# A recommendation tower on one core: the sixth pair of tables is looked up by matmul for half the batch and gathered for the other half

## The diff under test

The pair (24, 25) gets 2 as its first tile. One-hot matrices, matmuls and the emptying of their banks then cover tiles 2 and 3 only for this pair (256 columns). Tiles 0 and 1 gather tables 24 and 25, which gives them 16 gathers and 17 vectors to transpose in five blocks (10 to 13, 14 to 17, 18 to 21, 22 to 25, and 26); tiles 2 and 3 keep 14 gathers and four blocks. The order of the steps is changed to fit: one more row block of tile 1 is put behind the fourth pair, and one row block of tile 2 instead of two behind the sixth.

```diff
-PAIRS = [((0, 1), 0), ((7, 10), 0), ((18, 19), 0), ((20, 21), 0), ((22, 23), 0), ((24, 25), 0)]
+PAIRS = [((0, 1), 0), ((7, 10), 0), ((18, 19), 0), ((20, 21), 0), ((22, 23), 0), ((24, 25), 2)]
...
-    after_pair = {0: rows[0][:1], 1: rows[0][1:3], 2: rows[0][3:] + rows[1][:1], 3: rows[1][1:2], 4: rows[1][2:],
-                  5: rows[2][:2]}
+    after_pair = {0: rows[0][:1], 1: rows[0][1:3], 2: rows[0][3:] + rows[1][:1], 3: rows[1][1:3], 4: rows[1][3:],
+                  5: rows[2][:1]}
...
-    steps += gram[0] + gram[1] + rows[2][2:] + gram[2] + rows[3][:2]
+    steps += gram[0] + gram[1] + rows[2][1:] + gram[2] + rows[3][:2]
```

## What the kernel has to compute

```python
e = jnp.stack([tbl_0[ids[:, 0]], ..., tbl_25[ids[:, 25]]], axis=1)      # (512, 26, 128)
all_vecs = jnp.concatenate([dense_proj[:, None, :], e], axis=1)         # (512, 27, 128)
interactions = jnp.einsum('bnd,bmd->bnm', all_vecs, all_vecs)
rows, cols = np.triu_indices(27, k=1)
z = jnp.concatenate([dense_proj, interactions[:, rows, cols]], axis=1)
h = jnp.concatenate([z, r_dense_proj], axis=1)
h = jnp.maximum(h @ W_top1 + b_top1, 0.0)                               # 512 wide
h = jnp.maximum(h @ W_top2 + b_top2, 0.0)                               # 256 wide
y = h @ W_top3                                                          # (512, 1)
```

## Where the time went without the edit

| what | value |
|---|---|
| time, median of 3 (lowest to highest) | 110.65 us (110.21 to 113.48) |
| profiled execution: time, span | 110.33 us, 108.5 us |
| PE busy | 94.8 us (87% of the span) |
| DVE busy | 63.4 us (58%) |
| POOL busy | 58.5 us (54%) |
| granted TensorE clock, all 40 slices | 9 of 9 tenths or more |
| gathers (L267) | 56, 57.7 us busy, 1031 ns each |
| pair matmuls with high and low (L424) | 96 of 396 ns and 96 of 391 ns |
| transposes of gathered vectors (L440) | 60 of 275 ns |

### Profiler output for the unedited kernel

One profiled execution on the slowest core, in us unless ns is written; L12 is line 12 of the kernel. 1 busy time (PEld: TensorE's weight loads), 2 busy tenths in 40 slices (PEclk: granted clock), 3 DMA queues, 4 the chain that ended last, 5 costly groups with the idle time before them and its releaser, 6 DMA issues.

```text
span 108.5 us, 2425 instructions
## 1 busy us (share of the span) xinstructions
PE 94.8 (87%) x1008; PEld 84.5 (78%) x1008; DVE 63.4 (58%) x99; ACT 40.3 (37%) x55; POOL 58.5 (54%) x63
## 2 busy tenths in 40 slices
PE   4963999999999999999994998953999799987972
PEld 4962888888888888888883996944999699976971
DVE  5087999999989999999705244250133232223131
ACT  3007703944945945926508334211301311200200
POOL 2067778777777777787776777777750000000000
PEclk9999999999999999999999999999999999999999
DMA  2999999977769579982111136744533002320000
GB/s 57 269 399 424 382 304 221 372 192 221 311 198 316 228 177 332 387 273 53 48 48 48 48 89 180 196 119 113 156 99 84 8 6 66 82 57 14 0 0 0
DMA packets 9044, 17.84 MB, mean 164 GB/s; under 512 B 4356, under 2 KB 5000, under 8 KB 9032
## 3 DMA queue, kind: packets, MB, share of 16 engines
q1 hardware_dynamic: 6952, 12.95, 37.0%
q0 software_dynamic: 1792, 3.67, 12.2%
q10 hardware_dynamic: 288, 1.05, 3.1%
HBM read 16.17 MB, written 1.49 MB: 163 GB/s over the span
## 4 chain that ended last, share of the span: by engine, by line
PE 77%; DMA 10%; ACT 4%; issue 3%; POOL 3%; DVE 1%; ACTq 0%
PE bank_ps L424 40%; PE bank_ps L482 13%; PE bank_ps L461 9%; PE bank_ps L498 7%; DMA raw<-hot_tables 6%; PE bank_ps L440 5%; DMA vecs<-tbl,idx 4%; POOL vecs L267 3%; PE bank_ps L508 2%; ACT XT L371 2%; ACT high L371 2%; DVE h2T L338 1%; ACTq L390 0%; DVE y L342 0%
## 5 line engine op out<-in xcount | busy, mean ns | idle before, releaser
L267 POOL DMA_INDIRECT vecs<-tbl,idx x56 | 57.7, 1031 | 21.3 <-issue 16.1
L327 DVE TENSOR_SCALAR hot<-hot_id,row 128x1024 fp32r<-128x1024 int32 x48 | 33.0, 756 | 2.8 <-DMA hot_id<-hot_ids 2.8
L424 PE MATMUL bank_ps<-hot,high 128*128 128x512 f32 x96 | 29.4, 396 | 2.5 <-ACT high L371 2.5
L424 PE MATMUL bank_ps<-hot,low 128*128 128x512 f32 x96 | 28.7, 391 | 0.0
L371 ACT ACTIVATE XT<-bank_ps 128x512 f32<-128x512 f32 (+1 forms) x24 | 20.3, 973 | 21.2 <-PE bank_ps L440 16.9
L424 PEld LDWEIGHTS bank_ps<-hot,high 128*128 128x128 f32 x96 | 17.6, 188 | 6.4 <-DVE hot L327 2.3
L424 PEld LDWEIGHTS bank_ps<-hot,low 128*128 128x128 f32 x96 | 18.0, 188 | 3.8
L461 PE MATMUL bank_ps<-XT 128*54 128x52 f32 x512 | 13.4, 213 | 2.9 <-ACT XT L371 2.2
L461 PEld LDWEIGHTS bank_ps<-XT 128*54 128x54 f32 x512 | 13.1, 130 | 3.5 <-issue 1.8
L334 DVE TENSOR_TENSOR low<-raw,high 128x1024 fp32r<-128x1024 f32 x12 | 14.1, 1219 | 1.3 <-ACT high L371 1.3
L371 ACT ACTIVATE high<-raw 128x1024 fp32r<-128x1024 f32 x12 | 12.4, 1089 | 6.7 <-DMA raw<-hot_tables 6.7
(11 more groups left out here) (22 smaller groups left out, 33.8 us busy)
## 6 DMA issues: line engine op xcount, KB each, us to landing
raw<-hot_tables SPq DMA_DIRECT2D x11, 512.0 KB, 7.2
hot_id<-hot_ids SPq DMA_DIRECT2D x5, 512.0 KB, 4.8
scratch<-GT SPq DMA_DIRECT2D x16, 91.0 KB
vecs<-tbl,idx POOLq DMA_INDIRECT x56, 4.3
w_sb<-w SPq DMA_DIRECT2D x1, 768.0 KB, 7.1
hot_id<-hot_ids ACTq DMA_DIRECT2D x1, 512.0 KB, 4.9
raw<-hot_tables ACTq DMA_DIRECT2D x1, 512.0 KB, 7.0
w1d_sb<-w SPq DMA_DIRECT2D x1, 512.0 KB, 10.8
```

The costliest lines, as they stand in the source:

```text
L267: pool.indirect_dma_start(vecs[:, t % 2, slot - BASE, :], None, tables[f], bass.IndirectOffsetOnAxis(ap=idx[:, t, f:f + 1], axis=0),).then ...
L327: dve.tensor_scalar(hot[:, c, :, first * P:], hot_id[:, i % 2, :, first * P:], row[:, c:c + 1], None, ALU.is_equal).then_inc(hot_set, 1)
L424: mm = nc.tensor.matmul(bank[PAIR_BANKS[i % 2][s]][:, first:, :].rearrange("p t b -> p (t b)"), part[:, i % 2, s, c, :], hot[:, c, s, firs ...
```

## A guess before measuring

The prediction took the kernel's second half to be bound by the gathers: 4.1 us at tile 3's second row block plus 0.8 us at the next, about 4.9, less 0.3, gave plus 4.6 and 115.2 us, range 113.5 to 116.7.

## On the chip

New time over old: 1.037, so slower.

The changed kernel took 115.74 us (median of 4 runs, 114.04 to 116.86), and the kernel before 110.43 us (4 runs, 109.40 to 113.48, this time with one more run). The ratio is 1.037 with a 95% interval of 1.025 to 1.049: slower by 3.7%, or about 4 us.

The account below looks back on a forecast made before the run.

Parts of the forecast that it names:

- PE to go on 4.1 us later: Before tile 3's second row block: PE needs the 53rd gather instead of the 49th, resuming near 79.0 instead of 74.89 us.
- second wait: At the next row block, PE ready about 83.2 us waits for the 57th gather, landing near 84.0: 0.8 us more lost.
- saved matmuls: Sixth pair's 32 matmuls lose half their columns, about 3.66 of 7.32 us; lying ahead of the waits, they only lengthen them.
- later row blocks of tiles 1 and 2: Blocks where the saved matmuls were also expected to make PE wait longer; no separate size given.
- landing time: From start of the 53rd gather to its landing: about 3.1 us, taken from the kernel before, whose block ran without a wait.
- Taking 0.3 us off for a lighter DVE: On the gathers: less one-hot work on DVE may quicken a few, so 0.3 us comes off, leaving plus 4.6.
- The way it named to no slowdown: In the gather chain: gathers land in 2.5 us and two slow issues of nearly 2 us vanish, giving about 112.2 us.

## Looking back

### Why the prediction was right

The prediction was 115.2 us with a range of 113.5 to 116.7; 115.74 was measured.

**The main cause: four gathers stand in the chain that PE waits for.** POOL issues gathers one behind the other from 6 us to the end of its list, in the second half 1.25 us a step, and PE waits for them. The change put four of them ahead of tile 2, so that the second row block of tile 3 waits for the 53rd instead of the 49th; the 53rd started at 75.93 us, the 49th had started at 70.90, and PE went on 4.77 us later. With these four gathers alone taken out of the changed kernel (a plain load in their place) the time was 111.71 us, 1.012 of the kernel before instead of 1.037. With four idle gathers alone put into the old kernel at the same place it was 115.61 to 119.80 us (1.049), and with the same four behind the last one 111.62 us (1.012). This part of the forecast held: it expected PE to go on 4.1 us later there and, with a second wait, 4.9 us later in all.

**The saved matmuls brought nothing, though not quite in the way forecast.** The forecast said that halving the sixth pair (about 3.66 of 7.32 us) would only make PE wait longer. In the trace the halved pair takes 3.91 us (58.37 to 62.28), so 3.41 were saved. PE's waits for gathers grew from 2.9 to 8.4 us, but the two new ones (3.40 and 2.36 us) lie ahead of the halved pair and can't come from it; the wait behind it was even a little shorter, 2.66 instead of 2.93 us. The saving went into making up a part of what those two waits had cost. In the kernel without the four gathers it did turn into waiting: the first gram started 2.93 us earlier, PE's waits for gathers behind it came to 4.57 us (1.84, 2.17 and 0.56), and the end was no earlier.

**Where it would wait was partly wrong.** Beside tile 3 the forecast named later row blocks of tiles 1 and 2. In tile 1 the first and the third waited (3.40 and 2.36 us). Tile 2's didn't: PE came to them so late that their gathers had landed. With dummy transposes in PE's gaps it came to the last of them 1.27 us sooner (70.49 against 71.76 us) and did wait, 0.67 us.

**The landing time was taken too short.** The forecast took about 3.1 us from the fact that the 53rd gather of the kernel before had landed when it was wanted, 3.1 us after its start. In the changed kernel it took 3.59 us, and PE went on at 79.66 us rather than 79.0. One value couldn't fit: of the gathers that ended PE's waits in tile 3, the 49th of the kernel before landed after 3.85 us, and the 57th beside dummy transposes after 2.54. Why it took longer wasn't isolated; the DMA engines' busy share between 75 and 80 us was 0.51 in both kernels.

**The second wait was right but hidden.** The forecast had PE wait another 0.8 us for the 57th gather, until 84.0 us. In the profiled execution it didn't, since the first layer of tile 0 took 5.20 instead of 3.57 us and came later than the gather. With dummy transposes that kept the clock up, the wait is there: 0.73 us, to 84.06 us.

**The clock wasn't forecast.** In the profiled execution of the changed kernel the granted clock fell to a mean of 0.66 between 80 and 85 us, after 2.66 us of idle time, and that cost 1.63 us, of which the 57th gather would have taken a part anyway. It differs from run to run: the run of 114.04 us has a span of 112.2 us, 3.7 us above the profiled 108.5 of the kernel before, so that even the 4.77 us of the first wait can't have been whole in it; no trace of it is kept, and where it was faster isn't shown. Nor does the mean clock tell the cost, as the run of 114.84 us and the profiled one of 116.64 us both had 0.970. The verdict doesn't hang on the clock: with the dummy transposes, at 0.997 to 1.000, the time was 115.78 us.

**Taking 0.3 us off for a lighter DVE was wrong.** The 53rd gather started at 75.93 us, and at 75.90 in the kernel before: nothing gained. DVE's one-hot work was also lightened less than forecast: half of a pair's 5.51 us was to go, and 1.5 us went (33.0 to 31.5 us busy), as an operation on 512 elements of each partition took about 0.5 us where one on 1024 took 0.69.

**That the number came so near is partly luck.** In the profiled execution the third row block of tile 3 came 6.40 us later than before, not 4.9, and the runs that the ratio uses lie only about 4 us above the kernel before; the medians, 5.3 us apart, fall between. With the dummy transposes that block came 4.97 us later, close to the 4.9, but there two deviations nearly cancel: the 57th gather started 0.46 us later than in the changed kernel and landed in 2.54 instead of 3.1 us.

**The way it named to no slowdown didn't come.** It wanted gathers to land in 2.5 us and two issues of nearly 2 us to vanish. The 53rd took 3.59 us to land, and issues of 1.97 and 1.64 us were still there. Its 112.2 us also looks too low: 0.6 us off the landing and about 1.9 off the two issues (1.97 and 1.96 us, to 1.02) take 115.2 to about 112.7.

### What to carry to other kernels

When two engines run beside each other and one paces the other through a list in fixed order, read from the chain of waits which entry ends each wait, and count how many entries the change puts ahead of it: entries times step is a first estimate of the price (here 5.0 us, of which 4.77 were seen at the awaited block), and what is saved on the waiting engine ahead of that entry is paid back as waiting. Adding the work without using it, once ahead of the awaited entry and once behind it, tells place from quantity. Follow the shift to the next waits as well, as the forecast did with the 57th gather, because a first wait that ends earlier may only hand over to the next.

### What the runs showed of the hardware

**Idle time of PE and the clock.** Waits of about 2 to 4 us were followed in several executions, though not all, by a stretch at a lower granted clock: 2.66 us of idle time, then 0.66 in the changed kernel; 2.36 us, then 0.72 earlier in the same execution; 2.84 us, then 0.72 in the old one with four gathers at the end; 4.09 us, then 0.50 from 38 to 41 us in the old one with four gathers ahead. But the kernel before, in its profiled execution, had 2.93 us and kept 1.00, and the changed one kept 1.00 from 37 to 43 us, around the end of its wait of 3.40 us. Dummy transposes in the gaps of the changed kernel brought all four runs to 0.997 to 1.000.

**Long gathers beside a two-input DVE operation.** Most gathers last 0.94 to 1.02 us, but a few 1.2 to 2.0, and several of these lie on DVE's subtraction that makes the low part. DVE's timeline in the changed kernel:

```profile
14.69 2.34 DVE L334 TENSOR_TENSOR low<-raw,high 128x1024 fp32r<-128x1024 f32 x2
...
40.25 2.36 DVE L334 TENSOR_TENSOR low<-raw,high 128x1024 fp32r<-128x1024 f32 x2 [1.95 <-ACT high L371]
```

And POOL's timeline in the same places:

```profile
15.88 1.97 POOL L267 DMA_INDIRECT vecs<-tbl,idx  x1 [0.30 <-issue]
...
40.66 1.64 POOL L267 DMA_INDIRECT vecs<-tbl,idx  x1 [0.30 <-issue]
```

The change leaves that subtraction as it is, which fits with the 0.3 us that didn't come. It isn't so each time: the subtraction from 22.35 us on met gathers of 1.02 and 0.94 us. The Trainium skill, SBUF — State Buffer, section "SBUF: two separate sides", says that DVE and GpSimd share a port pair under an exclusive lock, and that a DVE operation with two SBUF inputs contends with a GpSimd operation that reads SBUF. The 1.97 and 1.64 us here agree with that in place, as both inputs of the subtraction and the indices of the gathers lie in SBUF, but no run took the subtraction away, so the link isn't shown.
